# Four heads in one product, with the solved rows stationary, in a blocked triangular solve

## The diff under test

`later_sums` now takes four heads in one product: the solved rows of four heads (4 x 8 columns) are stationary, the four heads' 32 probability columns each (4 x 32) are moving. The result holds all 16 pairs of solved rows and probabilities of the four heads, of which the four with the same head are wanted. VectorE transposes the whole result in two halves of 512 columns into `crossed`, by 32 x 32 blocks, and a further transposition reads only the wanted diagonal pieces into `later`. So that four heads' rows lie side by side, the solved rows of the first three sub-blocks are kept in a new tile `own` instead of `Apos`; GpSimd copies them from `own` to `Apos` in the last sub-block.

```diff
+        crossed = sb("crossed", [P, SUB // 4, 4 * (SUB + HD)])
+        own = sb("own", [P, 4, SUB, HD])
...
+        own_kept = sem("own_kept")
+
+        def kept_rows(c, d0, d1):
+            ks = slice(c * SUB, (c + 1) * SUB)
+            return rows[ks, d0:d1, :, :] if c == NSUB - 1 else own[ks, :, :, d0:d1].rearrange("p g t d -> p d g t")
...
             def later_sums(c):
                 pe.wait_ge(act_kept, c)
                 pe.wait_ge(dve_kept, c)
-                for t in range(SUB):
+                for u in range(SUB // 4):
                     for g in range(4):
-                        row = (I * BH + 4 * t + g) * (HD + 1)
-                        last = nc.tensor.matmul(wide[SUB * g:SUB * (g + 1), t * HD:(t + 1) * HD],
-                                                Ed[0:c * SUB, SUB * g + t, c * SUB:(c + 1) * SUB], Apos[0:c * SUB, row:row + HD],
+                        heads = slice(SUB * g + 4 * u, SUB * g + 4 * u + 4)
+                        last = nc.tensor.matmul(wide[SUB * g:SUB * (g + 1), u * P:(u + 1) * P],
+                                                own[0:c * SUB, g, 4 * u:4 * u + 4, :].rearrange("p t d -> p (t d)"),
+                                                Ed[0:c * SUB, heads, c * SUB:(c + 1) * SUB],
                                                 start=True, stop=True, skip_group_check=True)
-                last.then_inc(later_mm, 1)
+                    if u % 4 == 3:
+                        last.then_inc(later_mm, 1)
...
-                nc.scalar.copy(rows[ks, 0:4, :, :], wide[ks, 0:half].rearrange("p (d g t) -> p d g t", d=4, g=4)).then_inc(act_kept, 1)
+                nc.scalar.copy(kept_rows(c, 0, 4), wide[ks, 0:half].rearrange("p (d g t) -> p d g t", d=4, g=4)).then_inc(act_kept, 1)
...
+                if c == NSUB - 1:
+                    pool.wait_ge(act_kept, c)
+                    pool.wait_ge(dve_kept, c)
+                    nc.gpsimd.tensor_copy(rows[0:c * SUB, 0:HD, :, :].rearrange("p d g t -> p g t d"), own[0:c * SUB, :, :, :]).then_inc(own_kept, 1)
                 for k in tiles[c]:
                     steps.send(pool, k)
...
-                nc.vector.tensor_copy(rows[ks, 4:8, :, :], wide[ks, half:2 * half].rearrange("p (d g t) -> p d g t", d=4, g=4)).then_inc(dve_kept, 1)
+                nc.vector.tensor_copy(kept_rows(c, 4, 8), wide[ks, half:2 * half].rearrange("p (d g t) -> p d g t", d=4, g=4)).then_inc(dve_kept, 1)
 
             def add_later(c):
-                dve.wait_ge(later_mm, c)
-                base(nc.vector.transpose(later[:, :, :], wide[:, 0:SUB * HD].rearrange("p (t d) -> p d t", d=HD)))
+                for i in range(2):
+                    dve.wait_ge(later_mm, 2 * (c - 1) + i + 1)
+                    last = nc.vector.transpose(crossed[:, 4 * i:4 * i + 4, 0:P], wide[:, i * half:(i + 1) * half].rearrange("p (u x) -> p u x", u=4))
+                base(last)
+                base(nc.vector.transpose(later[:, :, :], crossed[:, :, :].rearrange("p u (h x) -> p u h x", h=4)[:, :, :, 0:HD].rearrange("p u h d -> p d u h")))
                 add_term(c, later[:, :, :])
```

More of the change, by code:

```diff
@@ L986, in next_loads @@
                         load_queries(sp, I + 1, b, Qmax[b], Qexp[b], q_stack, max_dram, pre_queries[b])
-                solve_block(nc, I, next_loads if I + 1 < LT else None, Ed, RT, before, rZ, Pn, prod, later, term, A, Apos, ident, bank, big[3], steps)
+                solve_block(nc, I, next_loads if I + 1 < LT else None, Ed, RT, before, rZ, Pn, prod, later, term, crossed, own, A, Apos, ident, bank, big[3], steps)
 def query_loads(I):
@@ L1207, in turn_probs, with solve_block @@
     return last
-def solve_block(nc, I, next_loads, Ed, RT, before, rZ, Pn, prod, later, term, A, Apos, ident, bank, wide, steps):
+def solve_block(nc, I, next_loads, Ed, RT, before, rZ, Pn, prod, later, term, crossed, own, A, Apos, ident, bank, wide, steps):
     k0 = I * steps.N // LT
```

## The computation

```python
probs = softmax(q @ k.T * scale + causal_mask)
L = eye(s) - tril(probs, -1)
rhs = diagonal(probs)[..., None] * v
A = solve_triangular(L, rhs, lower=True)      # s = 512, 128 systems, 8 columns each
attn_output = A.transpose(0, 2, 1, 3).reshape(b, s, 128) @ Wd.T + bd
```

## Where the time went without the edit

| | |
|---|---|
| time, median of 3 runs | 1374.09 us (1368.44 to 1375.2) |
| span of the profiled execution | 1369.4 us |
| TensorE matmul busy | 979.6 us (72%) |
| VectorE busy | 901.0 us (66%) |
| ScalarE busy | 464.5 us (34%) |
| GpSimd busy | 334.7 us (24%) |

### Its profile

One profiled execution on the slowest core, in us unless ns is written; L12 is line 12 of the kernel. 1 busy time (PEld: TensorE's weight loads), 2 busy tenths in 40 slices (PEclk: granted clock), 3 DMA queues, 4 the chain that ended last, 5 costly groups with the idle time before them and its releaser, 6 DMA issues. The chain is left out here.

```text
span 1369.4 us, 29557 instructions
## 1 busy us (share of the span) xinstructions
PE 979.6 (72%) x10741; PEld 772.7 (56%) x10762; DVE 901.0 (66%) x3559; ACT 464.5 (34%) x1066; POOL 334.7 (24%) x390
## 2 busy tenths in 40 slices
PE   5376499990647134986779976879986788987754
PEld 5165399990512022665656565756665676766653
DVE  5656282224779344889878889778878882049867
ACT  2233244444224100431225521225541127951215
POOL 1277155550027363011220011210002131012221
PEclk9989699995559667986679976679996689987767
DMA  9398588855116874520314410313411203421018
GB/s 222 43 202 230 129 239 245 228 145 159 32 39 182 262 190 118 144 59 11 80 36 118 106 52 10 102 44 106 126 55 36 79 26 115 137 61 42 25 31 232
DMA packets 241824, 153.95 MB, mean 112 GB/s; under 512 B 80432, under 2 KB 226096, under 8 KB 241424
## 3 DMA queue, kind: packets, MB, share of 16 engines
q1 hardware_dynamic: 232528, 133.04, 37.8%
q0 software_dynamic: 9152, 19.02, 4.2%
HBM read 96.76 MB, written 55.24 MB: 111 GB/s over the span
## 5 line engine op out<-in xcount | busy, mean ns | idle before, releaser
L1184 DVE TENSOR_REDUCE mx<-banks 128x1 f32<-128x384 f32 (+3 forms) x352 | 202.9, 635 | 56.6 <-PE banks L1108 50.8
L1364 DVE TENSOR_TENSOR prod<-A,Kst_Pn 128x8 f32<-128x8 f32 (+30 forms) x992 | 183.1, 228 | 0.6
L1370 DVE TENSOR_REDUCE A<-prod 128x4 f32<-128x8 f32 (+30 forms) x992 | 177.7, 223 | 0.0
L1164 ACT ACTIVATE Eoff<-banks 128x256 f32<-128x256 f32 (+2 forms) x192 | 114.9, 598 | 86.7 <-PE banks L1093 77.6
L800 POOL DMA_INDIRECT o_dram<-step_o,step_to x80 | 80.2, 1003 | 250.2 <-ACT step_o L789 238.0
L1166 ACT ACTIVATE Ed<-banks 128x256 f32<-128x256 f32 x256 | 98.0, 383 | 111.1 <-PE banks L1093 111.1
L1104 PE MATMUL banks<-masks,identb 128*128 128x128 bf16 (+2 forms) x352 | 89.0, 253 | 60.9 <-DMA Qmax<-q_stack 51.0
L1091 PE MATMUL banks<-Qexp,Kst_Pn 128*128 128x256 bf16 x640 | 115.4, 282 | 21.4 <-DMA Qmax<-q_stack 15.2
L1299 POOL TENSOR_TENSOR A<-A,Kst_Pn 128x256 f32<-128x256 f32 x16 | 14.5, 905 | 439.1 <-DVE Kst_Pn L1329 439.1
L1108 PE MATMUL banks<-Kst_Pn,Qmax 128*128 128x128 bf16 (+3 forms) x491 | 115.6, 305 | 0.0
L756 PE MATMUL banks<-step_xT,step_w 128*128 128x256 f32 x320 | 104.5, 484 | 2.1 <-issue 1.5
(11 more groups left out here) (197 smaller groups left out, 1817.0 us busy)
## 6 DMA issues: line engine op xcount, KB each, us to landing
Kst_Pn<-k_stack SPq DMA_DIRECT2D x32, 512.0 KB, 4.1
rows_dram<-blank SPq DMA_DIRECT2D x12, 858.0 KB, 12.1
e_w<-in_L_w1T_dram SPq DMA_DIRECT2D x39, 256.0 KB, 3.2
e_w<-in_L_w2T_dram SPq DMA_DIRECT2D x39, 256.0 KB, 3.4
Qmax<-q_stack SPq DMA_DIRECT2D x64, 96.0 KB
Qexp<-q_stack SPq DMA_DIRECT2D x64, 96.0 KB
Kst_Pn<-k_stack SPq DMA_DIRECT2D x16, 384.0 KB, 4.1
step_xt<-rows_dram SPq DMA_DIRECT2D x40, 132.0 KB, 2.4
```

Of the source, the lines that this page charges most:

```text
L1164: nc.scalar.activation(Eoff[:, n % 4, 0:I, :, :].rearrange("p j h q -> p (j h q)"), big[n % n_big][:, 0:I * 2 * P], ACT.Exp, scale=scale)
L1184: nc.vector.tensor_reduce(out, logits, AX_X, ALU.max, negate=True).then_inc(max_done, 1)
L1364: nc.vector.tensor_tensor(prod[:, ds, 0:r + 1], A[:, ds, k0:k0 + r + 1], Pn[:, c * SUB + r:c * SUB + r + 1, 0:r + 1].broadcast_to([P, HD / ...
L1370: nc.vector.tensor_reduce(A[:, ds, k0 + r], prod[:, ds, 0:r + 1], AX_X, ALU.add).then_inc(row_done, 1)
```

## Expected

VectorE was taken to set the order, waiting 38.2 us for the later products in 12 places. Per place -0.85 + 0.65 + 0.1 - 0.25 = -0.35 us, twelve times about -4 us: 1369 us, range 1358 to 1382.

## Measured

Run time went down by 0.91%.

| | kernel before | changed kernel | ratio (95% interval) |
|---|---|---|---|
| first timing, median of 4 and 4 runs | 1372.45 us | 1359.88 us | 0.9909 (0.9889 to 0.9929) |
| second timing, beside a later experiment, median of 7 and 4 runs | 1368.39 us | 1358.95 us | 0.9930 (0.9905 to 0.9956) |
| span of the profiled execution | 1369.4 us | 1357.6 us | |
| records of all engines | 29557 | 24981 | |

The change made the kernel about 0.8% faster, 9 to 13 us, two to three times the 4 us that the sum of the prediction gave.

A forecast was written before the change was run, and what follows sets the result against it.

The forecast's parts named there:

- within half a per cent: Predicted outcome for the whole kernel: time within half a per cent of the kernel before, chance 0.41.
- faster: Predicted outcome for the whole kernel: changed kernel faster than the kernel before, chance 0.40.
- the products' term: At each of 12 places, from first product to VectorE's start: 5.05 us falls to 4.2 us, booked as -0.85 us.
- The multiplication by twelve: Net -0.35 us at one place, taken for all twelve places: about -4 us.
- The price of the added transpositions: VectorE, each place: two 512-column transpositions from PSUM, the first hidden behind the products, the second on the path, +0.65 us.
- The pick: VectorE's transposition of the wanted pieces, each place: a little slower than the old 0.45 us, +0.1 us.
- The kept rows: VectorE's copy of solved rows, each place: rows 32 bytes apart instead of 144, so -0.25 us.
- The strongest other side: GpSimd's copy holds VectorE 3 us per block, transpositions take 1.0 us: 4 x 3 + 12 x 0.1, about 1387 us; slower 0.19.

## Looking back

### Why the prediction held, and which of its steps did not

**The main cause.** The change is faster because TensorE no longer waits for its own instructions. Before, each of the 12 places where a sub-block's later products are formed issued 128 small products, 256 records and 256 weight loads, in a burst; at every place TensorE then stood idle for 1.1 to 2.9 us in the middle of it, twice at one place, 19.8 us in all, with nothing in the program to wait for. Each of these 13 breaks ended 1.2 to 1.5 us after a transfer of instructions had ended. With 64 records a place that idle time is gone. Splitting the new products back to 256 records a place, with operands and transpositions left as they are, brought 21.2 us of such idle time back, behind the same records of each burst, and the time rose to 1381.3 us, against 1360.7 us for a split into 128 records, which had none. The instructions come by transfers of 16.4 KB: 86 of them in the kernel with 256 records a place, 74 with 128, 68 with 64. What decides when such a block is requested was not tried and stays open.

The Trainium skill, page "Runtime: NRT & Kernel Launch", section "Instruction fetch mechanics", says that instructions are refilled in 16 KiB blocks of 256 while the engine executes, and that crossing a block costs little as the fetch is mostly hidden. The trace agrees with the block (18 packets fewer for 4608 instructions fewer); in this burst it does not agree with the rest, as 1.1 to 2.9 us stood open at each of the 12 places, and the measurement decides.

**The direction and the range.** A time of 1369 us within 1358 to 1382 was predicted, a gain of about 4 us; measured were 1359.9 us, a gain of 12.6 us, and 9.4 us on repetition. The sum was too small by two to three times; the cause that it named, shorter products, was not the one at work. So the range held partly by luck: 1359.9 us lies 2 us above its lower edge. The forecast gain of 0.3% stood for a time within half a per cent, which was given 0.41; the measured gains of 0.9% and 0.7% belong to "faster", given 0.40.

**The step that failed: the products' term.** The prediction took the 5.05 us from the first product to VectorE's start, at one place, for products at work, estimated 4.2 us for the new ones from a like stretch of the attention's sums, and booked 0.85 us. Of those 5.05 us, 1.06 were idle time inside the burst, which the prediction did not see. Without a stall the old products would take about 3.6 us, an estimate from a run with every second step of four left out, whose 128 records took 1.89 us; the new ones take 3.6 us, not 4.2. So by this estimate the products became no shorter, and what left the burst was its stall. Also, the place that was read had the shortest stall of the twelve; the mean is 19.8 / 12 = 1.65 us.

**The multiplication by twelve.** The prediction summed its terms to 0.35 us less at one place and took that twelve times. At the place that was read this came true, 6.60 us before and 6.22 us after for the stretch from the end of the kept-rows copy to the first product of the recurrence, but by luck, as the misses cancelled: VectorE's last wait for the products ended 1.36 us earlier instead of 0.85, and the transpositions and the kept rows below came out dearer. The other places gave 0.4 to 2.5 us, the most where the stalls were longest. The twelve bursts, 5.5 us on the mean against 4.9 us at this place, would have shown it beforehand.

**The price of the added transpositions.** The prediction took 0.65 us for one of 512 columns from PSUM; it was 0.72 where it stood alone. The pick, the further transposition that reads only the wanted pieces, took 0.67 us against 0.45 for the old transposition, 0.22 more where 0.1 was taken. The first of the two transpositions of 512 columns was to hide behind the products. It does so only in a block's third place; in the other two VectorE is busy with other work until the products are nearly done, and both halves then follow back to back (1.32 us from 630.57), with no wait for TensorE. With all three replaced by the one old transposition, which makes the values wrong and leaves every other instruction, the kernel took 1349.0 us, against 1359.0 for the changed kernel beside it: the change gives back 10 us of what it gains.

**The kept rows.** The prediction took 0.25 us off VectorE's copy of the solved rows, as they now lie 32 bytes apart instead of 144. It took 1.05 us before and 1.07 us after: no gain.

**The strongest other side.** The prediction's strongest way to a slower kernel was that GpSimd's copy of the kept rows holds VectorE for 3 us in each block. The copy takes 1.43 us, and the addition on VectorE beside it, once in each block, takes 1.16 us where it took 0.43 before; that addition comes ahead of a wait for TensorE (0.39 and 0.91 us), so it costs nothing. The Trainium skill, page "SBUF — State Buffer", section "Who interferes with whom", says that a VectorE instruction with two SBUF inputs contends with a GpSimd instruction that reads SBUF; the trace agrees, 1.16 against 0.43 us, with the addition ending 0.25 us after the copy. The addition in the kernel before, at the place that was read:
```profile
889.65 0.43 DVE L1318 TENSOR_TENSOR A<-A,later_term 128x256 f32<-128x256 f32 x1
```

**The balance.** With the new products and only the one old transposition behind them the kernel took 1349.0 us, against 1368.4 us for the kernel before: the products alone win 19.4 us, and the added transpositions lose 10.0 of them again. The stretches from the end of the kept-rows copy to the first product of the recurrence say the same, 85.9 us in all before, 63.8 in that run and 75.7 in the changed kernel. Less the 19.75 us of stalls, the stretches before would be 66.1 us. By this estimate the old scheme, if its stalls were removed in some other way, would be faster than the changed one; that was not run with all heads, only with half of them left out (1341.2 us).

### What to carry to other kernels

Before a stretch of many small products is costed by its columns or its clock, look whether its records run without a break: idle time put down to "issue" inside a burst, with an instruction packet ending 1.2 to 1.5 us ahead of the restart, was here a cost by the number of instructions and not by the work. Merging products then paid although three quarters of what they compute is thrown away, as the picking cost less (10 us) than the stalls (19.8 us). Take such a price from all places of a line and not from one.

### What the runs showed of the hardware that was not expected

At a granted clock of 0.50, in four column groups in turn, 64 records of 128 columns and 128 of 64 both took 3.6 us: twice the records with the same columns in all did not lengthen the burst. 256 records of 32 columns took 2.98 + 0.95 us around their break at the first place, and 256 of 8 columns 2.95 + 0.92 us: a quarter of the columns did not shorten it.

Each burst of 256 records with their weight loads ran dry once, and in one place twice; of the twelve bursts of 128 records of 8 columns only one did (1.4 us), and none of the twelve of 64 columns. The breaks came behind the same records of each burst with 8 columns and with 32, and TensorE went on 1.2 to 1.6 us after an instruction packet had ended, in all 27 breaks of the three runs that had any.
